# Expert stage with inner activations computed transposed, and expert outputs scattered to two table halves

**Profile.** The page is one execution under the profiler, slowest core; times in us unless marked ns, Lnnn a source line. Parts: engine busy times, 40 slices in busy tenths (PEclk is TensorE's granted clock), DMA queues, the critical chain, the costliest instruction groups (busy, mean ns, idle before and its releaser), DMA issues. The chain is left out here.

```text
span 1870.0 us, 22491 instructions
## 1 busy us (share of the span) xinstructions
PE 1409.4 (75%) x5784; PEld 1031.6 (55%) x5784; DVE 1103.8 (59%) x3163; ACT 921.9 (49%) x2173; POOL 972.3 (52%) x967
## 2 busy tenths in 40 slices
PE   4988788878878838999576766766754672999992
PEld 3645555555555527888455555544543562666661
DVE  4458889888888889667633333344443643455441
ACT  1557778777767736654444444344333341333330
POOL 2376777777777400000277777777775144233332
PEclk9998988888788779999788888898787765899997
DMA  3644444454444230000455555555554822333334
GB/s 116 150 130 127 144 147 138 145 147 135 140 132 134 83 130 1 1 38 1 163 163 159 154 162 160 152 163 160 153 162 119 307 90 68 57 61 60 58 61 91
DMA packets 128682, 222.67 MB, mean 119 GB/s; under 512 B 25377, under 2 KB 90149, under 8 KB 128109
## 3 DMA queue, kind: packets, MB, share of 16 engines
q0 software_dynamic: 50656, 125.37, 25.9%
q1 hardware_dynamic: 77900, 95.86, 15.8%
HBM read 168.44 MB, written 55.90 MB: 120 GB/s over the span
## 5 line engine op out<-in xcount | busy, mean ns | idle before, releaser
L147 POOL DMA_INDIRECT ag_rows<-ztab,src_s x416 | 393.7, 946 | 406.6 <-POOLq L485 280.1
L598 POOL DMA_INDIRECT ga_rows<-htab,src_s x416 | 431.5, 1037 | 187.7 <-issue 117.0
L318 PE MATMUL ag_psA<-ag_rows,ag_hot 128*128 128x256 f32 x832 | 260.0, 467 | 184.8 <-issue 116.1
L166 DVE TENSOR_TENSOR second<-second,ag_psA 128x256 f32 x416 | 175.2, 421 | 300.7 <-PE ag_psA L318 221.8
L318 PEld LDWEIGHTS ag_psA<-ag_rows,ag_hot 128*128 128x128 f32 x832 | 186.0, 233 | 247.1 <-issue 167.6
L1315 PE MATMUL ga_bank<-ga_rows,second 128*128 128x273 f32 x832 | 283.7, 477 | 2.7 <-DVE acc L815 2.4
L237 ACT ACTIVATE ag_off<-iota,base 128x128 f32<-128x128 f32 x416 | 132.6, 389 | 258.7 <-PE ag_psA L318 249.5
L1315 PEld LDWEIGHTS ga_bank<-ga_rows,second 128*128 128x128 f32 x832 | 176.5, 231 | 50.2 <-DVE acc L815 8.9
L815 DVE TENSOR_TENSOR acc<-acc,ga_bank 128x273 f32 x416 | 177.7, 427 | 34.9 <-PE ga_bank L1315 21.3
L383 POOL DMA_INDIRECT otab<-ex_y,ex_rows x56 | 87.4, 1561 | 188.3 <-DMA otab<-ex_y,ex_rows 151.6
L419 ACT ACTIVATE ex_xT<-ex_psX,ex_beta,ex_gamma 128x128 f32<-128x128 f32 x112 | 45.1, 453 | 187.8 <-PE ex_psX L441 187.8
(11 more groups left out here) (446 smaller groups left out, 2398.2 us busy)
## 6 DMA issues: line engine op xcount, KB each, us to landing
stab<-ag_blank SPq DMA_DIRECT2D x40, 662.5 KB
ga_rel<-dtab SPq DMA_DIRECT2D x26, 512.0 KB, 4.3
w<-in_f_W SPq DMA_DIRECT2D x2, 4096.0 KB, 19.7
ex_rows<-stab SPq DMA_DIRECT2D x56, 132.5 KB, 2.1
ga_rows<-htab,src_s POOLq DMA_INDIRECT x416
second<-ctab SPq DMA_DIRECT2D x208, 32.0 KB
ag_rows<-ztab,src_s POOLq DMA_INDIRECT x416, 2.8
htab<-acc SPq DMA_DIRECT2D x2, 1716.0 KB, 7.3
```

The lines of the kernel that those rows point to most:

```text
L147: nc.gpsimd.indirect_dma_start(out=rows[:, st % R, k, :], out_offset=None, in_=ztab, in_offset=bass.IndirectOffsetOnAxis(ap=K.src_s[:, st ...
L166: nc.vector.tensor_tensor(K.agg[:, bass.ds(n, 1), :], K.agg[:, bass.ds(n, 1), :], psA[a % G][:, 0:D].unsqueeze(1), ALU.add).then_inc(added, 1)
L318: nc.tensor.matmul(psA[j][:, 0:D], hot[:, st % 2, j, :], rows[:, st % R, j, :], start=True, stop=True).then_inc(acc_full, 1)
L598: nc.gpsimd.indirect_dma_start(out=rows[:, b % U, k, 0:TW], out_offset=None, in_=htab, in_offset=bass.IndirectOffsetOnAxis(ap=K.src_s[:, b ...
```

**Timings so far.**

- median of 3 runs: 1879.08 us
- the profiled execution, its time: 1871.75 us
- its span: 1870.0 us
- expert stage, from its first row load on the chain of waits: 1587.6 us to the end
- TensorE busy, 1620 to 1720 us, at a granted clock of 1.00: 99.86 us of 100
- VectorE, ScalarE, GpSimd busy in the same stretch: 51.11, 31.77, 34.35 us
- last matmul of the stage ends: 1838.3 us
- addition by indirect DMA, GpSimd's part (56 times): 1561 ns each
- DMA traffic, 1860 to 1870 us: 250 GB/s

**Task.**

```python
E, K, D, H, DOUT = 8, 2, 256, 512, 256
xn = (x - mu) * jax.lax.rsqrt(var + EPS) * gamma + beta
logits = jnp.einsum('bsd,de->bse', xn, Wr) + br
top_vals, top_idx = jax.lax.top_k(logits, K)
w = jax.nn.softmax(top_vals, axis=-1)
w_full = jnp.einsum('bsk,bske->bse', w, jax.nn.one_hot(top_idx, E, dtype=w.dtype))
for e in range(E):
    h = jax.nn.gelu(jnp.einsum('bsd,dh->bsh', xn, W1[e]) + b1[e], approximate=False)
    y_e = jnp.einsum('bsh,hd->bsd', h, W2[e]) + b2[e]
    y = y + y_e * w_full[..., e, None]
...
x = x + y
```

**Patch.** W1 is no longer the moving operand but the stationary one: VectorE copies the tile's expert's W1 (128 partitions x 1024) to a buffer, and eight products of 128 columns (four blocks, two halves of the depth) leave the activations transposed in PSUM. The four transposes by TensorE, the buffers `pre` and `h` and VectorE's copy go away; b1 becomes the bias of four gelu instructions of ScalarE. The output table gets two halves, one for each node's first and one for its second choice (marked by a negative share); each slot is written once, by an indirect DMA without addition, up to four of them under way. `spread` no longer stores x. At the end both halves are loaded in five parts, VectorE adds x and subtracts the second half, and each part is stored to the output.

```diff
@@ aggregate: the blank rows of otab are not written any more
-                sp.dma_start(otab[T * P:, :], blank[:, 0:D]).then_inc(stab_zero, 16)
@@ experts, SyncE
                         if j >= RX:
-                            sp.wait_ge(added, 16 * (j - RX + 1))
+                            sp.wait_ge(y_ready, j - RX + 1)
...
-                sp.wait_ge(added, 16 * ST)
-                wide = lambda a: a.rearrange("(a b) d -> a (b d)", b=TN)
-                sp.dma_start(wide(out), wide(otab[0:N, :])).then_inc(stored, 16)
+                for h in range(RY):
+                    sp.wait_ge(collected[h], 16 * len(range(h, ST, RY)))
+                halves = [otab[k * HALF:k * HALF + T * P, :].rearrange("(t p) d -> p t d", p=P) for k in range(2)]
+                for c, (a, b) in enumerate(CHUNKS):
+                    sp.dma_start(A[:, a:b, :], halves[0][:, a:b, :]).then_inc(parts_in[c], 16)
+                    sp.dma_start(B[:, a:b, :], halves[1][:, a:b, :]).then_inc(parts_in[c], 16)
...
+                for c, (a, b) in enumerate(CHUNKS):
+                    sp.wait_ge(out_ready, c + 1)
+                    sp.dma_start(out_rows[:, a:b, :], A[:, a:b, :]).then_inc(stored, 16)
...
@@ experts, GpSimd
                     pool.wait_ge(y_ready, j + 1)
-                    if j > 0:
-                        pool.wait_ge(added, 16 * j)
                     nc.gpsimd.indirect_dma_start(
-                        out=otab, out_offset=bass.IndirectOffsetOnAxis(ap=rows[:, j % RX, D:D + 1].bitcast(u32), axis=0),
-                        in_=y[:, j % RY, :], in_offset=None, compute_op=ALU.add).then_inc(added, 16)
+                        out=otab, out_offset=bass.IndirectOffsetOnAxis(ap=target[:, j % RY:j % RY + 1].bitcast(u32), axis=0),
+                        in_=y[:, j % RY, :], in_offset=None).then_inc(collected[j % RY], 16)
@@ experts, VectorE
-                    nc.vector.tensor_tensor(pre[:, j % 2, :].unsqueeze(1), psU[j % 2][:, :].unsqueeze(1), b1[:, bass.ds(e, 1), :], ALU.add).then_inc(pre_ready, 1)
...
-                        nc.vector.tensor_copy(hT[:, j % 2, :], psH[:, :]).then_inc(hT_ready, 1)
+                    if j >= 2:
+                        dve.wait_ge(u_full, j - 1)
+                    nc.vector.tensor_copy(w_now[:, j % 2, :, :].unsqueeze(1), w1[:, bass.ds(e, 1), :, :]).then_inc(w_ready, 1)
...
+                        nc.vector.tensor_scalar(second_choice[:, at], share, 0.0, float(HALF), ALU.is_le, ALU.mult)
+                        nc.vector.tensor_scalar(unused[:, at], token, T * P, float(j % RY * P), ALU.is_ge, ALU.mult).then_inc(choice_set, 1)
+                        dve.wait_ge(choice_set, j + 1)
+                        nc.vector.scalar_tensor_tensor(target[:, at], second_choice[:, at], unused[:, at], token, ALU.add, ALU.add)
...
+                    dve.wait_ge(parts_in[c], 32)
+                    nc.vector.tensor_tensor(A[0:n, a:b, :], A[0:n, a:b, :], X[0:n, a:b, :], ALU.add).then_inc(x_added, 1)
+                    dve.wait_ge(x_added, c + 1)
+                    nc.vector.tensor_tensor(A[0:n, a:b, :], A[0:n, a:b, :], B[0:n, a:b, :], ALU.subtract).then_inc(out_ready, 1)
@@ experts, ScalarE
-                    nc.scalar.activation(act_h[:, j % 2, :], pre[:, j % 2, :], ACT.Gelu).then_inc(h_ready, 1)
+                    for m in range(M):
+                        last = nc.scalar.activation(hT[:, j % 2, m * P:(m + 1) * P], psU[j % 2][:, m * P:(m + 1) * P], ACT.Gelu,
+                                                    bias=flat(b1[:, bass.ds(e, 1), m:m + 1]))
@@ experts, TensorE
-                    for c in range(C):
-                        last = nc.tensor.matmul(psU[j % 2][:, :], xT[:, j % 2, c, :], flat(w1[:, bass.ds(e, 1), c, :]), start=(c == 0), stop=(c == C - 1))
+                    for m in range(M):
+                        for c in range(C):
+                            last = nc.tensor.matmul(psU[j % 2][:, m * P:(m + 1) * P], w_now[:, j % 2, c, m * P:(m + 1) * P],
+                                                    xT[:, j % 2, c, :], start=(c == 0), stop=(c == C - 1))
...
-                            last = nc.tensor.transpose(psH[:, m * P:(m + 1) * P], act_h[:, j % 2, m * P:(m + 1) * P], K.ident[:, :])
@@ spread
-                sp.dma_start(K.b1[:, :, :], I["f1_b1"].partition_broadcast(P)).then_inc(K.experts_loaded, 16)
+                sp.dma_start(K.b1[:, :, :], I["f1_b1"]).then_inc(K.experts_loaded, 16)
-                for a, b in GROUPS:
-                    sp.wait_ge(x_done, b)
-                    sp.dma_start(o_rows[:, a:b, :], X[:, a:b, :]).then_inc(o_stored, 16)
-                sp.wait_ge(o_stored, 16 * NG)
...
-                    nc.vector.tensor_tensor(xs[:, g % 2, 0:n, D + 1:SW], left[:, 0:n, :], eq[:, 0:n, :], ALU.add)
+                    nc.vector.tensor_tensor(xs[:, g % 2, 0:n, D + 1:SW], left[:, 0:n, :], eq[:, 0:n, :], ALU.subtract)
```

More of the change, by code:

```diff
@@ L36 @@
 SW = D + 1 + NE
+HALF = (T + 1) * P
 def node_tiles(nc, K, eng, s, n):
@@ L89, in _, with aggregate @@
                 pool.tensor_copy(K.iota[:, :], iotai[:, :])
-def aggregate(nc, I, K, ztab, stab, otab):
+def aggregate(nc, I, K, ztab, stab):
     fp32, i32, ALU, ACT = mybir.dt.float32, mybir.dt.int32, mybir.AluOpType, mybir.ActivationFunctionType
@@ L137, in _ @@
                 sp.dma_start(slots[:, NE * TN, :], blank[:, :]).then_inc(stab_zero, 16)
-                sp.dma_start(otab[T * P:, :], blank[:, 0:D]).then_inc(stab_zero, 16)
-                sp.wait_ge(stab_zero, (NE * TN // FILL + 2) * 16)
+                sp.wait_ge(stab_zero, (NE * TN // FILL + 1) * 16)
             @block.gpsimd
@@ L330, in experts, with sb @@
 def experts(nc, I, K, stab, otab, out):
-    fp32, u32, ALU, ACT = mybir.dt.float32, mybir.dt.uint32, mybir.AluOpType, mybir.ActivationFunctionType
+    fp32, i32, u32, ALU, ACT = mybir.dt.float32, mybir.dt.int32, mybir.dt.uint32, mybir.AluOpType, mybir.ActivationFunctionType
     M = FF1 // P
     R, RY, RX = 4, 4, 8
+    FULL = N // P
+    CHUNKS = [(0, 6), (6, 12), (12, 18), (18, FULL)]
     with ExitStack() as ctx:
-        def sb(n, shape):
-            return ctx.enter_context(nc.sbuf_tensor(f"ex_{n}", shape, fp32))
+        def sb(n, shape, dt=fp32):
+            return ctx.enter_context(nc.sbuf_tensor(f"ex_{n}", shape, dt))
         def ps(n):
@@ L345, in experts @@
         gamma, beta = sb("gamma", [P, C]), sb("beta", [P, C])
[L346 to L351, removed]
+        rows, xT, hT, y = sb("rows", [P, RX, SW]), sb("xT", [P, 2, C, P]), sb("hT", [P, 2, FF1]), sb("y", [P, RY, D])
+        w_now = sb("w_now", [P, 2, C, FF1])
+        second_choice, unused, target = sb("second_choice", [P, RY]), sb("unused", [P, RY]), sb("target", [P, RY], i32)
+        A, B, X = K.G, K.agg, K.X
+        psX, psU, psO = ps("psX"), [ps("psU0"), ps("psU1")], [ps("psO0"), ps("psO1")]
+        rows_in, collected = [sem(f"rows_in{h}") for h in range(RX)], [sem(f"collected{h}") for h in range(RY)]
+        x_full, xT_ready, u_full, h_ready, o_full, choice_set, y_set, y_ready, stored = (
+            sem(n) for n in ("x_full", "xT_ready", "u_full", "h_ready", "o_full", "choice_set", "y_set", "y_ready", "stored"))
+        w_ready = sem("w_ready")
+        parts_in, x_added, out_ready = [sem(f"parts_in{c}") for c in range(len(CHUNKS) + 1)], sem("x_added"), sem("out_ready")
         flat = lambda a: a.rearrange("p a n -> p (a n)")
@@ L369, in _ @@
                         if j >= RX:
-                            sp.wait_ge(added, 16 * (j - RX + 1))
+                            sp.wait_ge(y_ready, j - RX + 1)
                         sp.dma_start(rows[:, j % RX, :], tiles[bass.ds(at[h], 1), :, :].rearrange("a p d -> (a p) d")).then_inc(rows_in[j % RX], 16)
-                sp.wait_ge(added, 16 * ST)
-                wide = lambda a: a.rearrange("(a b) d -> a (b d)", b=TN)
-                sp.dma_start(wide(out), wide(otab[0:N, :])).then_inc(stored, 16)
-                sp.wait_ge(stored, 16)
+                for h in range(RY):
[4 more added lines that the diff above has]
+                    sp.dma_start(B[:, a:b, :], halves[1][:, a:b, :]).then_inc(parts_in[c], 16)
+                rest = N - FULL * P
+                sp.dma_start(A[0:rest, FULL, :], halves[0][0:rest, FULL, :]).then_inc(parts_in[-1], 16)
+                sp.dma_start(B[0:rest, FULL, :], halves[1][0:rest, FULL, :]).then_inc(parts_in[-1], 16)
+                out_rows = out[0:FULL * P, :].rearrange("(t p) d -> p t d", p=P)
+                for c, (a, b) in enumerate(CHUNKS):
+                    sp.wait_ge(out_ready, c + 1)
+                    sp.dma_start(out_rows[:, a:b, :], A[:, a:b, :]).then_inc(stored, 16)
+                sp.wait_ge(out_ready, len(CHUNKS) + 1)
+                sp.dma_start(out[FULL * P:N, :], A[0:rest, FULL, :]).then_inc(stored, 16)
+                sp.wait_ge(stored, 16 * (len(CHUNKS) + 1))
             @block.gpsimd
@@ L389, in _, with weights @@
                 dve.wait_ge(loaded, 96)
```

(113 more changed lines are left out.)

**Predicted.** The prediction took TensorE, then serial additions from about 1690 us, to bound the expert stage. Loop -31 us, end +27 us and fewer transfers -2 us summed to -6 us: 1873 us, range 1854 to 1893 us.

**Effect.** Run time went down by 1.5%.

The changed kernel takes 1850.04 us, the median of 4 runs (1846.36 to 1852.41), against 1878.86 us before: 28.8 us less. The ratio taken over the runs is 0.9853, with a 95% interval of 0.9831 to 0.9874 (the two medians divided give 0.9847). The forecast was 1873 us, in a range of 1854 to 1893 us.

The account below looks back on a forecast made before the run.

Parts of the forecast that it names:

- the missing stores: Stage before the experts: fewer transfers, as x is no longer stored, may give 2 us.
- the price of the new W1 product: Expert stage, TensorE: sixteen 128-column instructions at 126 ns each, 2.02 us, replace four of 512 columns costing 1.73 us.
- Who sets the pace before: Expert stage before: TensorE early, 4.10 us a tile; from about 1690 us the serial additions, 4.53 us.
- the rest of the forecast's tile: Expert stage, TensorE: old 4.10 us tile less 0.43 us for four transposes and 1.73 us for old W1.
- way to the slower side: Short products cost 141 ns, 4.2 us a tile; loop gains 18 us, end costs 32 us more: 1893 us; slower 0.34.
- Small pieces of the loop: Expert loop: eighth W2 product at 1629.97 us, 48 further tiles to near 1822, then 5 us to land: 1827 us.
- The new end: Kernel end: 6.4 MB in, 3.2 MB out, 37 us, plus 3 us arithmetic: 40 us, a loss of 27 us.
- the top of the range: Whole kernel: 1893 us, the time if the short products cost 141 ns and the end 32 us more.
- The sign: Whole kernel: faster by 6 us; chances 0.49 faster, 0.17 no change, 0.34 slower.

**Why the prediction was wrong.**

The main cause of the outcome is that the change lifted two limits, of which one lay close behind the other. Before, the additions by indirect DMA came 4.54 us apart, and TensorE's work was 4.10 us a tile. With the additions replaced by plain writes alone a result came every 4.09 us, and the stage took 242.6 us instead of 270.0 us; the new end took back 22 us, and the kernel took 1870.7 us, 7 us less than before. With the new W1 product alone it took 1880.2 us, no gain, since the additions stayed 4.61 us apart. With both it took 1850.0 us: a result every 3.69 us, the stage 50.6 us shorter, the end 21.9 us longer.

The forecast of 1873 us missed this by 23 us. The stage gained 50.6 us where 31 us were forecast (19.6 us), the end cost 21.9 us where 27 us were (5 us), and 2 us forecast for the missing stores did not come. The step that failed by most is the price of the new W1 product.

Point by point:

- **Who sets the pace before.** The forecast had TensorE set it up to about 1690 us and the additions after that. The additions set it from the first one at 1604 us on, 4.54 us apart in the mean. The chain of waits went through TensorE there because it was the last to release each step, while the delay was stored in the buffers. The product alone, which should have gained in that stretch by this reading, gained nothing. The wrong reading did not enter the sum, which took the old end of the stage as it was measured and counted the new one from TensorE's work.
- **The new W1 product, the term that was mis-sized most.** The forecast took 126 ns for one of its sixteen 128-column instructions, from the ratio of 143 to 245 ns in another stage, and so 3.96 us a tile. Measured were 111 ns and 3.73 us, which over 48 tiles is 11 us. The right price was in the forecast itself: it had worked out 0.11 us for a 128-column transpose with a weight load in this very stage (measured 110 ns), and did not use it. The ratio came from busy time divided by count, and that counts the overlap at the end of each run of eight as well: one run with 129 columns was busy for 1.05 us while the next group started after 0.90 us (113 ns an instruction), and one with 256 columns was busy for 1.99 us while the next group started after 1.82 us, so the short product looked dearer than it was. The clocks differed too: all products with 129 columns ran between 76 and 135 us, at a mean clock of 0.94, and 96 of the 104 with 256 columns later, at 0.80 to 0.87. By busy time over count the new instruction measures 124 ns (111.0 us / 896), near the forecast's 126 ns, but the rest of the forecast's tile was added up from spacings.
- **Weight loads.** The forecast's way to the slower side was that the short products cost 141 ns, as sixteen weight loads would not hide. They did hide: 896 loads with a mean of 194 ns stand beside instructions spaced 111 ns apart, with TensorE busy 100.00 of 100 us. The Trainium skill, page "TensorE: Matmul & The Clock Gate", section "Architectural detail: the array is 16× 32×32, not 1× 128×128", says that the queue pulls weight loads ahead of running matmuls. The trace agrees.
- **Small pieces of the loop.** The first seven tiles were counted at the old 4.10 us, 2.6 us too much. From the first row load to the first W2 product it took 11.0 us, 2.6 us less than before, where the forecast had no change. The last tile has no W1 product beside it and is 2 us shorter. From the end of the last product to the landing it took 3.7 us and not 5. With the 11 us of the term above this makes 19.5 of the 20 us by which the stage's gain, 50.6 us, exceeded the 31 us forecast.
- **The new end.** Forecast 27 us more, measured 21.9 us. The forecast took three times the 12.4 us of one copy of 3.2 MB within memory, 37.2 us, and 3 us for the last part's arithmetic. The arithmetic behind the last load took 0.9 us, and the rest of the end 33.4 us. In their middle the loads into SBUF ran at 385 GB/s. The copy had run at 340 GB/s from 1860 to 1865 us and at 160 GB/s in its last 5 us, and this slow tail was counted three times; the new end has one (111 and 16 GB/s in its last 9 us). With one half not loaded (3.2 MB less) the end shrank by 8.9 us.
- **The stage before.** Forecast 2 us less for the missing stores. With the stores put back the kernel took 1846.6 us, no more than without. The routing stage up to the first row load was in fact 4.3 us longer in the changed kernel's trace (171.1 us, where it was 166.8 us). But it was 165.8 us in the changed kernel with one half of the table not loaded at the end, and 171.1 us with the write of the blank rows put back. It went with TensorE's granted clock; what moves the clock there stays open.
- **A slip in the slower side.** With 4.2 us a tile the forecast had the loop gain only 18 us. By its own count, 48 tiles at 0.24 us more than 3.96 us, it is 19 us, so the top of the range comes out 1 us too high.
- **What was right.** That the additions and TensorE lie close together; that the serial wait goes; that VectorE and ScalarE have room (46.8 and 49.6 us busy of 100); and that the end takes back much. The sign was right, and the gain of 6 us was nearly five times too small.

A finding beside the question: holding each scatter until the one before had landed changed nothing (1846.7 us). The gain came from a plain write being shorter than an addition, not from overlap among the plain writes. Whether additions that overlap would have served as well was not run. The two table halves are what allows a plain write at all.

**What to carry to other kernels.**

When two limits lie about 10% apart, price each half of the change by the limit that is left. Lifting only the faster limit gained nothing here, and lifting only the slower one gained as far as the next limit (4.54 to 4.09 us a tile). Look at the period of the serial engine from its first operation on, not only at the chain of waits: a few buffers can hide a slower consumer for twenty tiles. Take an instruction's price from the spacing of starts and not from busy time over count, and from the nearest stage at the same granted clock, even from another operation of the same columns, before a ratio from elsewhere.

**What the runs showed of the hardware.**

A float32 product of 128 columns with a fresh 128x128 weight each time costs 111 ns an instruction when TensorE is kept busy at a clock of 1.00, one of 256 columns 216 ns and one of 512 columns 430 ns (two instructions to a product). Cutting 512 columns into four times 128 cost 3% here, 1.78 us against 1.72 us a tile.

VectorE copied 128x1024 float32 within SBUF in 0.69 us, as long as it took before for 128x512 out of PSUM. GpSimd's part of a plain scatter was 972 ns in the kernel without that copy and mostly 1167 ns beside it. Both in the changed kernel's timeline:

```profile
...
1690.46 0.69 DVE L412 COPY ex_w_now<-w 128x1024 f32 x1
...
1690.83 1.17 POOL L400 DMA_INDIRECT otab<-ex_y,ex_target  x1 [2.57 <-DVE ex_y L434]
...
```

The Trainium skill, page "SBUF — State Buffer", section "SBUF: two separate sides", says that such a copy locks GpSimd out of a port pair that the two share while it writes DMA descriptors. The trace agrees in direction, at 0.2 us. With each scatter held back until the one before had landed, some scatters fell beside no copy, and they took 0.97 us again. The effect was not the same everywhere: with the additions kept and the copy added, most additions stayed at 1.56 us though a copy ran within them (1.62 us in the mean). It cost the changed kernel nothing, as GpSimd had 2.6 us to spare a tile.

An addition by indirect DMA cost GpSimd 1561 ns against 972 ns for a plain scatter of the same rows, and landed 3.8 us after its start against 2.5 us.
